# A larger descriptor scratch area for GpSimd's transfers in a two-layer graph network with mixture-of-experts blocks

**Profiler page.** The page is one execution under the profiler, slowest core; times in us unless marked ns, Lnnn a source line. Parts: engine busy times, 40 slices in busy tenths (PEclk is TensorE's granted clock), DMA queues, the critical chain, the costliest instruction groups (busy, mean ns, idle before and its releaser), DMA issues. The chain is left out here.

```text
span 3262.2 us, 31149 instructions
## 1 busy us (share of the span) xinstructions
PE 1170.3 (36%) x4890; PEld 800.0 (25%) x4891; DVE 1264.6 (39%) x2766; ACT 465.3 (14%) x1463; POOL 1794.8 (55%) x1821
## 2 busy tenths in 40 slices
PE   3380691000553016988943001000018000215990
PEld 2130461000221006963423001000004000215990
DVE  5533433333444346441113343333334333621322
ACT  2240110000110013431112011000002001302430
POOL 3577777777677740000017777777776776143330
PEclk9685555555776557988977555555557555557995
DMA  5666666666566620026336666666666664312222
GB/s 168 193 207 208 205 208 205 211 207 207 186 207 208 204 85 30 0 27 149 133 138 211 207 207 208 206 206 206 207 201 197 207 206 139 133 51 73 71 63 121
DMA packets 217932, 530.62 MB, mean 163 GB/s; under 512 B 79844, under 2 KB 97770, under 8 KB 214637
## 3 DMA queue, kind: packets, MB, share of 16 engines
q0 software_dynamic: 99744, 245.21, 26.2%
q1 hardware_dynamic: 118146, 284.94, 25.0%
HBM read 263.80 MB, written 266.05 MB: 162 GB/s over the span
## 5 line engine op out<-in xcount | busy, mean ns | idle before, releaser
L352 POOL DMA_INDIRECT G<-htab,index_sb x808 | 779.0, 964 | 702.6 <-DMA index_sb<-index 455.3
L352 POOL DMA_INDIRECT G<-btab,index_sb x808 | 779.5, 965 | 270.9 <-issue 209.3
L365 DVE SCALAR_TENSOR_TENSOR G<-G,keep 128x256 f32<-128x256 f32 x808 | 391.9, 485 | 607.2 <-DMA G<-htab,index_sb 567.2
L365 DVE SCALAR_TENSOR_TENSOR G<-G,pen 128x256 f32<-128x256 f32 x808 | 391.7, 485 | 596.4 <-DMA G<-btab,index_sb 563.4
L1177 PE MATMUL PS<-arena,xTs 128*125 128x512 f32 x400 | 180.5, 605 | 22.2 <-ACT arena L1149 22.2
L1330 PE MATMUL PS<-ident,arena 128*128 128x128 f32 x1 | 0.5, 474 | 457.4 <-DVE arena L1365 457.4
L1584 POOL DMA_INDIRECT node_ys<-ys,XT x56 | 68.5, 1222 | 151.8 <-DVE ys L1822 151.8
L607 PE MATMUL PS<-arena 128*128 128x256 f32 x8 | 3.8, 651 | 339.2 <-DVE nrm L662 339.2
L1330 PEld LDWEIGHTS PS<-ident,arena 128*128 128x128 f32 x1 | 0.2, 184 | 457.7 <-DVE arena L1365 457.7
L1689 PE MATMUL PS<-xTs,G 128*128 128x128 f32 x896 | 111.6, 279 | 0.1
L382 PE MATMUL PS<-ident,G 128*128 128x128 f32 x4 | 1.3, 434 | 303.7 <-DVE G L365 303.7
(11 more groups left out here) (353 smaller groups left out, 2238.7 us busy)
## 6 DMA issues: line engine op xcount, KB each, us to landing
hist<-G SPq DMA_DIRECT2D x404, 512.0 KB
htab<-arena SPq DMA_DIRECT2D x25, 1000.0 KB
G<-btab,index_sb POOLq DMA_INDIRECT x808, 2.8
G<-htab,index_sb POOLq DMA_INDIRECT x808, 2.8
arena<-in_ffn_W_dram SPq DMA_DIRECT2D x2, 4096.0 KB
slots<-ys SPq DMA_DIRECT2D x4, 1799.0 KB, 35.1
XT<-slots SPq DMA_DIRECT2D x56, 128.5 KB, 2.1
arena<-node_ys SPq DMA_DIRECT2D x10, 625.0 KB
```

The source lines that it names most:

```text
L352: nc.gpsimd.indirect_dma_start(K.G[:, s, :], None, L.table, bass.IndirectOffsetOnAxis(ap=K.index_sb[:, s:s + 1], axis=0)).then_inc(K.lande ...
L365: nc.vector.scalar_tensor_tensor(K.G[:, s, :], K.G[:, (s - 1) % RING, :], L.factor[:, bass.ds(i * RING + s, 1)], K.G[:, s, :], L.op0, L.op ...
```

**Old kernel.**

| | before |
|---|---|
| median of the runs | 3251.87 us |
| profiled execution, its span | 3262.2 us |
| PE busy | 1170.3 us (36%) |
| VectorE (DVE) busy | 1264.6 us (39%) |
| ScalarE (ACT) busy | 465.3 us (14%) |
| GpSimd (POOL) busy | 1794.8 us (55%) |
| DMA traffic | 530.62 MB, mean 163 GB/s |
| queue of GpSimd's transfers (q0) | 99744 packets, 245.21 MB |

**Reference program.**

```python
xn = _layernorm(x)
x = x + L0_gnn(xn, src, dst) + L0_mix(xn)     # gnn: relu(theta(x_dst - x_src) + phi(x_src)), segment_max over dst
x = x + L0_ffn(_layernorm(x))                 # 8 experts, top 2
xn = _layernorm(x)
x = x + L1_gnn(xn, src, dst, edge_type) + L1_mix(xn)   # gnn: h_all[src, edge_type], segment_sum over dst
x = x + L1_ffn(_layernorm(x))                 # 8 experts, top 2 of each node
```

**Patch.**

```diff
-    nc = bacc.Bacc("TRN2", target_bir_lowering=False, num_devices=1)
+    nc = bacc.Bacc("TRN2", target_bir_lowering=False, num_devices=1, dynamic_dma_scratch_size=32768)
```

**Estimate beforehand.** The prediction took GpSimd's preparation of the 1616 gathers, 1.25 us each, to set the pace, with memory not behind. It summed 1616 gathers x 0 ns = 0 us, so 3252 us, with a range of 3243 to 3261 us.

**Outcome.** The edit hardly moved the run time (-0.15%).

The changed kernel took 3246.91 us, the kernel before 3251.91 us, medians of 20 runs each. The ratio is 0.9985 (95% interval 0.9979 to 0.9992): 5 us faster, small, but clear of noise.

What follows compares the result with a forecast made beforehand.

Steps and rivals of the forecast that it cites:

- removes no wait that I can find: At GpSimd's indirect transfers, above all the 1616 gathers: the change removes no wait, adds no instruction and moves only addresses; 0 us.
- 1616 x 0 ns: The sum over the 1616 gathers that GpSimd paces: 0 us on the path, time staying near 3252 us.
- The argument from durations: At GpSimd's issues: a gain is doubtful, as their whole spread is a few hundred ns, not a wait for landing.
- The argument from what is in flight: At the gathers: transfers land 2.8 us after issue, two to five are on their way, and memory is not behind.
- The gain that it priced at up to 30 us: Some slower gather issues come from the area: 18.5 ns times 1616, 3222 us at best; faster by over 0.2%, chance 0.09.
- The loss by shifted addresses: Shifted addresses or larger area lengthen descriptor preparation at gathers: 30 us, to 3282 us; slower by over 0.2%, chance 0.10.

**Why the prediction was wrong.**

**The verdict.** The forecast was no change, 3252 us, with 3243 to 3261 us as the range. The kernel before took 3251.91 us and the changed one 3246.91 us, ratio 0.9985 (0.9979 to 0.9992). The time lies in the range and within 0.2%, but it moved by 5.0 us, and the forecast said that nothing would.

**The main cause.** Near the end of the kernel GpSimd issues 50 scatters to the experts, one every 1.49 us. With the descriptor area of 16384 bytes it stood still once, for 3.63 us in place of 0.30, ahead of the scatter with index 39. With 32768 bytes it doesn't, and the 50 scatters take 76.8 us in place of 80.1. The experts wait for them, so 3.3 of the 5.0 us come off the end there; the interval of the gain, 2.6 to 6.8 us, holds 3.3 us, and the other 1.7 us stay open. Four things show it. With a quarter of the area the standstill comes ahead of index 9, 18, 27, 36 and 45, and the kernel is 12 us slower (ratio 1.004, 1.0025 to 1.0054). With only the addresses moved as the larger area moves them, the ratio is 1.0002 (0.9992 to 1.0011) and the standstill stays, at 3.61 us. With the old area and the scatters counted on five semaphores with waits between, the standstill is gone, and the ratio is 0.9995 (0.9986 to 1.0004) in one series and 0.9988 (0.9978 to 0.9997) in another. And with those semaphores and waits, 16384 and 32768 bytes take 3249.47 and 3249.84 us (medians of 12 runs each).

**The step that failed: "removes no wait that I can find".** The prediction said that the change removes no wait, and put its gain at nothing. The sum took the cost of the area at the gathers alone, 1616 x 0 ns. That term holds: a gather takes 946 ns before and 947 ns after. But the kernel has other indirect transfers, and the wait that the change removes stood in the profile of before, in GpSimd's list of waits: 18.0 us in 48 idle times that end on nothing, the longest 3.6 us, where the usual one is 0.3 us. The chain that sets the end held it too, as a piece of 3.63 us.

**The argument from durations looked at the wrong column.** The prediction doubted a gain because the whole spread of issues is a few hundred ns: 1208 ns for the longest gather against 946 in the median. The standstill isn't in the duration of any transfer instruction: the scatters take 1.18 to 1.25 us with 4096 bytes as with 32768. It is in the idle time before one. The duration doesn't hold the transfer either: a scatter's instruction is over after 1.19 us, and its rows have landed only 3.8 us after its start (medians).

**The argument from what is in flight would have missed the standstills too.** The prediction counted two to five gathers on their way and found no wait that the change could remove. For the scatters the count is as low: about three are on their way (3.8 us to landing, one issue every 1.49 us), and yet with 4096 bytes GpSimd stood still after nine. If it is room in the area that it stood still for, this room wasn't free again when a scatter had landed; that is an inference from these numbers. What made the difference is the semaphore. With 4096 bytes and one semaphore for all 50 scatters the standstills came with and without added waits, even three scatters after a point at which GpSimd had waited for all to land. With the scatters on five semaphores in turn and no wait added, they were gone (one profile each, last stage 530.6 us against 545.8 us). The gathers rotate over 16 semaphores, and at a quarter of the area they showed no standstill either. Nor did bursts of 25 gathers on five semaphores that had been used before, which speaks against the rival that it helped because the five were new; one new semaphore for all scatters was not tried. The standstills ended when the last scatter issued had landed. In the kernel before, the scatter with index 38 has landed 3.84 us after its start, and the next one starts at 4.82 us. With 4096 bytes all five standstills end 0.64 us after the landing of the last scatter issued, whether that comes 3.80 or 4.23 us after its start. What GpSimd does inside, and why five semaphores help, is not shown; what the runs show is the spacing, that a standstill ends at a fixed time behind the last landing, and the cure.

**The two rivals of the prediction.** The gain that it priced at up to 30 us, from gathers slower than the median, didn't come: the mean fell from 964.5 to 962 ns, 4 us in all in one pair of profiles, and a kernel with the old area had 962 ns too. The loss by shifted addresses, priced at the same 30 us, didn't come either (ratio 1.0002).

**What stays open.** Between the first two profiles the stage behind the last gather is 4.7 us shorter (533.7 and 529.0 us), of which the standstill is 3.3 us. About 1 us of the rest may come from the shifted addresses: behind the start of the last scatter all four profiles with them took 297.4 to 297.7 us, and all seven without took 298.2 to 299.2 us, the kernel before 299.2. Why is not known, and the times alone can't show it. The standstill is worth 3.3 us, 0.10%. The changed kernel gained 0.15% (0.08 to 0.21) and in a second series 0.21% (0.12 to 0.30), whose lower end is 3.9 us at 3262 us. The pair of kernels without any standstill, at 16384 and at 32768 bytes, shows no second effect, but its intervals are 0.1% wide on either side, so 1 to 3 us beyond the standstill are neither shown nor ruled out. The 21 us between the first two profiles aren't the effect: the shorter gather stages of the first profile after weren't there in the second (1034.8 and 1031.3 us, before 1033.7 and 1031.5 us), and one of 1025.2 us came with a quarter of the area.

**What to carry to other kernels.**

Before the size of GpSimd's descriptor area is called harmless, look at every line that issues indirect transfers, and there at the longest idle time that ends on "issue", not at the length of the instructions and not at the busiest line alone. A row such as "18.0, 48, 3.6" holds one outlier in 48, and if the chain that sets the end passes through it, the whole outlier counts. Not every outlier is the area's: the 2.6 to 13.7 us ahead of the gather with index 592 in each gather stage, some of which the profile puts down to "issue" too, stood there with 4096, 16384 and 32768 bytes. If a burst of transfers counts on one semaphore, rotating it over a few did here what a larger area does (76.9 us for the scatters, even at a quarter of the area), without the SBUF that the larger area takes (16384 bytes of each partition here).

**What the runs showed of the hardware.**

- With one semaphore for 50 scatters of 125 rows of 1028 bytes, GpSimd stood still for 3.2 to 3.6 us ahead of every ninth scatter at 4096 bytes of area per partition, once in 50 (ahead of index 39) at 16384 bytes, and never at 32768 bytes. The first standstill came ahead of the tenth scatter at 4096 bytes and ahead of the fortieth at 16384. An estimate from these, if it is the room in the area that ran out and the area is free at the first scatter: a scatter takes between 410 (16384 / 40) and 420 bytes (16384 / 39) of each partition, and 32768 bytes hold at least 78 of them, more than the 50 here.
- A wait of GpSimd in between doesn't start the count anew: at 4096 bytes the standstills kept their distance of nine across the pause of 3.8 us ahead of index 25, and across eight written waits (one profile).
- A standstill ended 0.64 us after the last scatter in flight had landed at 4096 bytes (ten of them), and 0.99 us after at 16384 bytes (two). A written wait for such landings ended 0.29 us after them (six).
- With the transfers on 5 semaphores (scatters) or 16 (gathers), 4096 bytes were enough for 50 scatters and for 808 gathers in a row with no such standstill. The rotation did not remove every difference that came with 4096 bytes: of the 56 scatters back from the experts (L1584), on eight semaphores, two waited 3.1 us in place of 2.5 in each of the four kernels with 4096 bytes, and the next wait was about 0.4 us shorter.
